# A three-stage fp32 transformer block: the output projection and the expert routing moved from a stage of their own into the attention loop

**Profiler page.** The page is one execution under the profiler, slowest core; times in us unless marked ns, Lnnn a source line. Parts: engine busy times, 40 slices in busy tenths (PEclk is TensorE's granted clock), DMA queues, the critical chain, the costliest instruction groups (busy, mean ns, idle before and its releaser), DMA issues. The chain is left out here.

```text
span 1991.5 us, 34084 instructions
## 1 busy us (share of the span) xinstructions
PE 1516.2 (76%) x8916; PEld 871.4 (44%) x8916; DVE 1291.8 (65%) x2087; ACT 1155.8 (58%) x1660; POOL 592.4 (30%) x607
## 2 busy tenths in 40 slices
PE   5885299999999899999999444555545999999923
PEld 3453133333333233333333123333334999999912
DVE  2335277777777677777777425454453888888757
ACT  3544188888878688888888401211122887887700
POOL 4232100000000000000000006666664677777710
PEclk8888599999999799999999755555655999999955
DMA  8433662114111411111000345555535555555489
GB/s 223 156 124 135 111 119 50 29 43 88 29 43 29 84 29 43 33 43 29 15 14 15 115 128 151 157 158 150 153 108 129 180 192 191 186 188 191 146 236 291
DMA packets 155064, 225.67 MB, mean 113 GB/s; under 512 B 30904, under 2 KB 130712, under 8 KB 154840
## 3 DMA queue, kind: packets, MB, share of 16 engines
q1 hardware_dynamic: 128680, 166.48, 30.2%
q0 software_dynamic: 18240, 45.24, 7.5%
q10 hardware_dynamic: 8064, 12.85, 2.0%
HBM read 110.19 MB, written 77.74 MB: 94 GB/s over the span
## 5 line engine op out<-in xcount | busy, mean ns | idle before, releaser
L953 DVE TENSOR_TENSOR sbias<-ps,bias 112x896 f32<-112x896 f32 x616 | 645.4, 1085 | 244.9 <-PE ps L1300 200.7
L761 ACT ACTIVATE prob<-sbias 112x896 f32<-112x896 f32 x616 | 575.5, 950 | 203.5 <-DVE sbias L953 183.2
L1300 PE MATMUL ps<-qst,kst 49*112 49x448 f32 x1568 | 313.8, 438 | 106.3 <-ACT prob L761 50.0
L1316 PE MATMUL ps<-prob,vst 112*32 112x448 f32 x3136 | 380.6, 558 | 3.6 <-DVE ob L939 2.4
L1300 PEld LDWEIGHTS ps<-qst,kst 49*112 49x112 f32 x1568 | 125.9, 173 | 463.6 <-DVE sbias L953 200.1
L677 POOL DMA_INDIRECT y_dram<-yv,xb x219 | 272.9, 1246 | 102.6 <-issue 76.6
L648 POOL DMA_DIRECT2D o_dram<-ob x56 | 30.3, 541 | 883.7 <-DVE ob L939 883.7
L666 POOL DMA_INDIRECT rows<-rw,idx x224 | 220.3, 983 | 154.8 <-issue 119.0
L1345 PE MATMUL ps<-on,pw_sb 128*128 128x448 f32 x112 | 92.7, 982 | 156.9 <-DVE on L1001 156.9
L1399 PE MATMUL ps<-x_r,w1c 128*128 128x384 f32 x584 | 168.4, 349 | 0.0
L1409 PE MATMUL ps<-h_r,w2c 128*128 128x384 f32 x584 | 167.5, 347 | 0.5 <-ACT yc L818 0.5
(11 more groups left out here) (186 smaller groups left out, 1853.1 us busy)
## 6 DMA issues: line engine op xcount, KB each, us to landing
w1c<-w1p SPq DMA_DIRECT2D x73, 512.0 KB
qst<-q_parts SPq DMA_DIRECT2D x168, 112.0 KB
xb<-rows SPq DMA_DIRECT2D x73, 193.5 KB, 2.6
q_parts<-qp SPq DMA_DIRECT2D x56, 224.0 KB, 2.0
o_dram<-ob POOLq DMA_DIRECT2D x56, 224.0 KB, 2.2
on<-o_dram SPq DMA_DIRECT2D x28, 448.0 KB
bc<-r_dram SPq DMA_DIRECT2D x56, 224.0 KB
yt<-y_dram SPq DMA_DIRECT2D x28, 448.0 KB, 7.9
```

The costliest lines, as they stand in the source:

```text
L761: nc.scalar.activation(prob[:, q % PSLOTS, 2 * hp:2 * hp + 2, :], src, ACT.Exp).then_inc(exp_done, 1)
L953: nc.vector.tensor_tensor(sbias[:, slot], ps[0:KC, BANKS[slot]:BANKS[slot] + 2, 0:QT], bias_rows(qt, r).unsqueeze(1).broadcast_to([KC, 2, ...
L1300: mm = nc.tensor.matmul(ps[0:KC, BANKS[slot] + e, 0:QT], kst[b][rows_e, pair, r * KC:(r + 1) * KC], qst[rows_e, qt, pair, :], start=True, ...
L1316: mm = nc.tensor.matmul(ps[j * VW:(j + 1) * VW, 4 + g, 0:QT], vst[b][:, r, GRP * g + j, :], prob[:, q % PSLOTS, j, :], start=(r == 0), sto ...
```

**Timings so far.**

| what | number |
|---|---|
| time, median of three | 1999.55 us |
| profiled execution: its own time / its span | 1993.19 us / 1991.5 us |
| TensorE (PE) busy | 1516.2 us, 76% |
| VectorE (DVE) busy | 1291.8 us, 65% |
| ScalarE (ACT) busy | 1155.8 us, 58% |
| GpSimd (POOL) busy | 592.4 us, 30% |
| granted TensorE clock, mean (1.0 is 2.4 GHz) | 0.848 |

**Reference program.**

```python
def attention(x):                       # x: layer-normed over channels
    q = (tokens(x) @ Wq)                # (4, 3136, 128), 8 heads of 16
    kv = layernorm(conv2x2_stride2(x) + sr_b) * ln_g + ln_b
    k, v = split(kv @ Wkv)              # 784 keys a batch
    attn = softmax(q @ k.T * 16**-0.5 + pos_emb[REL][:, :784])
    return (attn @ v) @ proj_w + proj_b
x = x + attention(_ln_c(x))
t = tokens(x)
def experts(xt):                        # xt: t, layer-normed over channels
    top_p, top_idx = top_k(softmax(xt @ Wr + br), 2)
    weights = top_p / top_p.sum(-1)
    xe = layernorm(xt) * ln_g[e] + ln_b[e]
    y[e] = gelu(xe @ W1[e] + b1[e]) @ W2[e] + b2[e]
    return sum(weights[k] * y[top_idx[k]] for k in (0, 1))
out = t + experts(_ln_t(t))
```

**Patch.** The third stage is gone as a stage. In the attention loop, which is now unrolled over 28 tiles and three more steps, a function `beside(n, p)` on VectorE and on ScalarE places a piece of the routing behind chosen pairs `p`: in step `n` tile `n-1` is divided by its sums and tile `n-2` is projected, added and turned; every second step two tiles are routed. The value sums stay in SBUF (`ob`), only the eight rows of sums go through DRAM and come back spread over the heads, and GpSimd multiplies. The value sums use one PSUM bank instead of two, and the freed bank (5) serves the projection, the turning, the logits and the places in turn. The bias of six pairs on TensorE and the list of those pairs stay. The queries of two tiles are held instead of seven. The split of the experts' weights moves into the first stage and goes to DRAM; W2 is read back to SBUF after the attention, and W1 is read from DRAM for each block (before: from SBUF). The operations that pick the experts of a token are the same as before. The diff, cut to its core; lines of the old third stage that are only taken out are left out:

```diff
-    o_dram = dram("o_dram", (NG, C, TOK), F32)
...
+    w1_dram = dram("w1_dram", (E, C, 2 * HID), F32)
+    w2_dram = dram("w2_dram", (E, 128, HC * 2 * C), F32)
...
-        qst = sb(mid, "qst", [128, NQ, HPT, QT], F32R)
+        qst = sb(mid, "qst", [128, 2, HPT, QT], F32R)
...
+            sp.dma_start(w1_sb[:], w1.rearrange("e c h -> c e h")).then_inc(w_src_in, 16)
+            sp.dma_start(w2_sb[:], w2.rearrange("e (j p) c -> p e j c", p=128)).then_inc(w_src_in, 16)
+            def store_q(i):
                 for u in range(U):
                     sp.wait_ge(ql_done, U * i + u + 1 + U)
                     for part in range(2):
                         sp.dma_start(q_parts[part, :, bass.ds((U * i + u) * QT, QT)], qp[:, part, u, :].bitcast(F32)).then_inc(qp_out[u], 16)
+            def store_weights(e):
+                sp.wait_ge(w_split, 4 * e + 4)
+                sp.dma_start(w1_dram[bass.ds(e, 1)].rearrange("e p n -> (e p) n"), w1s[:].rearrange("p w h -> p (w h)").bitcast(F32)).then_inc(w_out, 16)
+                sp.dma_start(w2_dram[bass.ds(e, 1)].rearrange("e p n -> (e p) n"), w2s[:].rearrange("p j w c -> p (j w c)").bitcast(F32)).then_inc(w_out, 16)
+            store_q(0)
+            with sp.Fori(1, NT // U) as i:
+                store_weights(i - 1)
+                store_q(i)
+            for e in range(NT // U - 1, E):
+                store_weights(e)
...
+            load_batch(0)
+            load_q(0, 0, q_in[0])
+            load_batch(1)
+            for n in range(NT + 2):
+                if n + 1 < NT:
+                    need(sp, qk_done, PPT * n)
+                    load_q((n + 1) % 2, n + 1, q_in[(n + 1) % 2])
+                if n < NT and n % NQ == 1 and NQ < n < NT - NQ:
+                    load_batch(n // NQ + 1)
+                m = n - 1
+                if 0 <= m < NT:
+                    need(sp, x2_done, m - 1)
+                    sp.dma_start(xr[:, m % V], x[:, m * QT:(m + 1) * QT]).then_inc(xr_in[m % V], 16)
+                    sp.wait_ge(o_done, NG * (m + 1))
+                    need(sp, r_out, 16 * (m - 1))
                     for g in range(NG):
...
+                        for j in range(GRP):
+                            row, to = j * VW + HD, (GRP * g + j) * (QT // 32)
+                            sp.dma_start(sums[to:to + QT // 32, m % V], ob[row:row + 1, m % V, g].rearrange("p (i c) -> p i c", c=32)).then_inc(sum_in, 16)
+                if m - 1 >= 0:
+                    sp.wait_ge(x2_done, m)
+                    sp.dma_start(x2_dram[:, (m - 1) * QT:m * QT], x2[:, (m - 1) % V]).then_inc(x2_out[(m - 1) % V], 16)
+                if 0 <= m < NT:
+                    sp.wait_ge(r_done, m + 1)
+                    sp.dma_start(r_dram[:, m * QT:(m + 1) * QT].rearrange("h (i c) -> h i c", c=32), sums[:, m % V]).then_inc(r_out, 16)
+                    sp.wait_ge(r_out, 16 * (m + 1))
+                    need(sp, on_done, NG * m)
+                    for g in range(NG):
+                        src = r_dram[g * GRP:(g + 1) * GRP, m * QT:(m + 1) * QT].unsqueeze(1).broadcast_to([GRP, VW, QT])
+                        sp.dma_start(bc[:, g], src).then_inc(bc_in, 16)
+            sp.wait_ge(pv_done, CPT * NT)
+            sp.wait_ge(w_out, 32 * E)
+            for e in range(E):
+                sp.dma_start(w2p[:, e].rearrange("p j w c -> p (j w c)").bitcast(F32), w2_dram[e]).then_inc(w2_in, 16)
...
-                sp.dma_start(w1c[:, s].rearrange("p w h -> p (w h)").bitcast(F32), w1p[:, bass.ds(e, 1)].rearrange("p e w h -> p (e w h)").bitcast(F32)).then_inc(w1_in[s], 16)
+                sp.dma_start(w1c[:, s].rearrange("p w h -> p (w h)").bitcast(F32), w1_dram[bass.ds(e, 1)].rearrange("e p n -> (e p) n")).then_inc(w1_in[s], 16)
...
+            def scale(m):
+                pool.wait_ge(bc_in, 16 * NG * (m + 1))
                 for g in range(NG):
...
+                    nc.gpsimd.tensor_tensor(ob[:, m % V, g], ob[:, m % V, g], bc[:, g], ALU.mult).then_inc(on_done, 1)
+            def scatter_rows(i):
+                need(pool, row_out, 16 * TOPK * VS * i)
                 for u in range(V):
...
+                    nc.gpsimd.tensor_copy(rw[:, u, :, :, C:ROW].bitcast(I32),
+                                          pair_no[:, (V * i + u) * SUB:(V * i + u + 1) * SUB, :].unsqueeze(3)).then_inc(pid_done, 1)
                 pool.wait_ge(idx_done, i + 1)
+                pool.wait_ge(row_done, VS * (i + 1))
+                pool.wait_ge(pid_done, V * (i + 1))
                 for u in range(V):
...
                     for a in range(SUB):
                         for k in range(TOPK):
                             nc.gpsimd.indirect_dma_start(
...
+                                rows, bass.IndirectOffsetOnAxis(ap=idx[:, u * SUB + a, k:k + 1], axis=0),
+                                rw[:, u, a, k, :], None).then_inc(row_out, 16)
+            for n in range(NT + 3):
+                if 1 <= n <= NT:
+                    scale(n - 1)
+                if routed(n) is not None:
+                    scatter_rows(routed(n))
...
+            def copy_tokens(m):
+                act.wait_ge(tr_done, m + 1)
+                need(act, row_done, VS * (m // V))
+                nc.scalar.activation(xt2[:, m % V].rearrange("p a c -> p (a c)"), ps[0:TT, 5, 0:SUB * C], ACT.Copy).then_inc(copied, 1)
+            def normalise(i, u, a):
+                need(act, row_out, 16 * TOPK * VS * i)
+                c = u * SUB + a
+                nc.scalar.activation(rw[:, u, a, :, 0:C], xt2[:, u, a].unsqueeze(1).broadcast_to([TT, TOPK, C]), ACT.Identity,
+                                     bias=small[:, 6, c:c + 1], scale=small[:, 5, c:c + 1]).then_inc(row_done, 1)
+            def beside(n, p):
+                if p == 20 and 2 <= n < NT + 2:
+                    copy_tokens(n - 2)
+                if n % 2 == 1 and n >= 3:
+                    i = (n - 3) // 2
+                    if p == 25:
+                        act.wait_ge(mv_done, 2 * i + 2)
+                        nc.scalar.activation(small[:, 0], mv[:, :, 1], ACT.Ln, bias=eps_k[0:TT]).then_inc(lnt_done, 1)
+                    if p == 26:
+                        act.wait_ge(lnt_done, i + 1)
+                        nc.scalar.activation(small[:, 1], small[:, 0], ACT.Exp, scale=-0.5).then_inc(rt_done, 1)
+                i = routed(n)
+                if i is not None:
+                    if p == 4:
+                        act.wait_ge(v2_done, i + 1)
+                        nc.scalar.activation(small[:, 3], small[:, 2], ACT.Ln, bias=eps_k[0:TT]).then_inc(ln2_done, 1)
+                    if p == 5:
+                        act.wait_ge(ln2_done, i + 1)
+                        nc.scalar.activation(small[:, 4], small[:, 3], ACT.Exp, scale=-0.5).then_inc(rt2_done, 1)
+                    if p == 9:
+                        act.wait_ge(scale_done, i + 1)
+                    if 9 <= p < 9 + VS:
+                        normalise(i, (p - 9) // SUB, (p - 9) % SUB)
+                    if p == 17:
+                        act.wait_ge(gap_done, i + 1)
+                        nc.scalar.activation(small[:, 10], small[:, 9], ACT.Exp).then_inc(ratio_done, 1)
+            for n in range(NT + 3):
                 for p in range(PPT):
...
+                    if n < NT:
+                        exps(n, p)
+                    beside(n, p)
...
+            def split_weights(e):
+                def of(a):
+                    return a[:, bass.ds(e, 1)]
+                need(dve, w_out, 32 * e)
+                nc.vector.tensor_scalar(w1s[:, 0], of(w1_sb).rearrange("p e h -> p (e h)"), fln[:, 0, bass.ds(e, 1)], None, ALU.mult).then_inc(w_split, 1)
+                nc.vector.tensor_copy(w2s[:, :, 0], of(w2_sb).rearrange("p e j c -> p (e j) c")).then_inc(w_split, 1)
+                dve.wait_ge(w_split, 4 * e + 2)
+                nc.vector.scalar_tensor_tensor(w1s[:, 1], of(w1_sb).rearrange("p e h -> p (e h)"), fln[:, 0, bass.ds(e, 1)],
+                                               w1s[:, 0].bitcast(F32), ALU.mult, ALU.subtract).then_inc(w_split, 1)
+                nc.vector.tensor_tensor(w2s[:, :, 1], of(w2_sb).rearrange("p e j c -> p (e j) c"), w2s[:, :, 0].bitcast(F32), ALU.subtract).then_inc(w_split, 1)
...
+            tokens(0)
+            dve.wait_ge(w_src_in, 32)
+            dve.wait_ge(f_in, 64)
+            split_weights(0)
+            with dve.Fori(1, NT // U) as i:
+                tokens(i)
+                split_weights(i)
+            for e in range(NT // U, E):
+                split_weights(e)
+            dve.wait_ge(fb_mm, 1)
+            dve.wait_ge(bt_in, 32)
+            nc.vector.tensor_tensor(b1t[:], b1t[:], ps[:, 7, 0:E * HC], ALU.add).then_inc(fb_done, 1)
+            nc.vector.tensor_tensor(wr_c[:], wr_sb[:], ps[:, 7, E * HC:E * HC + E], ALU.subtract).then_inc(wrc_done, 1)
...
+                need(dve, proj_done, n - 1)
```

(148 more changed lines are left out.)

436 lines of the change are left out of this document (118 added, 318 removed).

**Effect.** Faster: a run takes 5.9% less time than it did.

The changed kernel takes 1889.07 us (median of four, 1873.83 to 1910.45), against 2000.99 us for the kernel before in the same rounds. The ratio is 0.9414 (95% interval 0.9352 to 0.9477), and the gain of 112 us is little more than half of the 202 us that were forecast. Its four executions spread by 2%, and they stand in the order of their mean granted clock: 1873.83 us at 0.860, 1885.08 at 0.850, 1893.06 at 0.845 and 1910.45 at 0.836. It lies more than 1.5% above the fastest, so it counts as slow and is left out of the ratio.

A forecast was written before the change was run, and what follows sets the result against it. The prediction took attention as close to bound by TensorE at full clock and the routing stage as bound by nothing for long. Its sum was 1999.55 - 415 + 118 + 60 + 35 = 1798 us, range 1745 to 1855 us.

The forecast's parts named there:

- The stage that went: Routing between attention and experts, at half clock and bound by nothing for long: its removal takes 415 us off the path.
- The work added to the attention: In each attention tile, routing pieces on TensorE and delayed pairs add 4.2 us, 36.3 instead of 32.1, times 28: 118 us.
- The forecast's 32.1 us for a tile: Attention of the kernel before: a tile takes 32.1 us at full clock, from ten tiles in 321 us.
- the forecast's 3.5: TensorE in an attention tile: 2.4 us for projection and logits at full clock, some 1.1 us for turning and counting.
- The idea that VectorE and ScalarE would take their pieces in their idle time: Attention: about 5 us a tile on VectorE and 3 us on ScalarE fit into idle time but delay the pairs behind.
- The granted clock: Attention, close to bound by TensorE at full clock; added projection and logits were priced at full clock, 2.4 us a tile.
- The forecast's term for the attention: Attention tiles grow by 4.2 us each over 28 tiles, 118 us in all.
- The wait for the sums: Attention: a late transfer of the sums, placed in the in-order streams, could stall the pairs; no size of its own.
- a way to the other side: Attention: misplaced pieces stall the pairs; at 12 us or more extra a tile, about 2015 us; chance of slower 0.02.
- The drain: After attention, the last two tiles' routing runs alone: 16 scatters 20 us, small steps and transfers some 40, together 60 us.
- The first stage: Ahead of the keys: weight split, 4 MB read and 8 MB written, and 33 small products in series add 35 us.
- W1 read from DRAM: Expert blocks: reading W1 from DRAM moves the same bytes for each block and was taken as neutral.

**Why the forecast had the direction and not the size.**

**The stage that went (forecast -415 us, measured -410).** The routing stage ran at half clock with no engine bound, from the last copy of the value sums at 1120.1 us to the first expert block at 1530.2 us. All of it left the path, and this is the cause of the gain. What came back is +210 us in the attention (forecast 118), +42 us in the first stage (35) and 74 us of drain (60). So of the 119 us by which the profiled execution misses the forecast gain, 92 are the attention's.

**The work added to the attention (forecast 4.2 us a tile, measured 2.9).** At full clock a tile takes 34.0 instead of 31.05 us. The forecast's 32.1 us for a tile of the kernel before is a mean over ten tiles with the change of batch among them. TensorE's new groups over the attention of the changed kernel:

```profile
L1350 PE MATMUL ps<-ob,pw_sb 128*128 128x448 f32 x105 | 51.0, 609 | 0.0
L1368 PE MATMUL ps<-wr_c,x 128*112 128x8 f32 x208 | 23.0, 246 | 0.0
L1359 PE MATMUL ps<-ident,x 128*112 128x128 f32 x104 | 17.8, 296 | 0.0
```

With the counting they are 107 us of TensorE, 3.8 a tile, part of it at half clock, and close to the forecast's 3.5. The idea that VectorE and ScalarE would take their pieces in their idle time held in the tiles at full clock, and TensorE was idle for 72 us of the attention against 77 us before.

**The granted clock (forecast: full, measured 0.85 on average). This is the step that failed, and the main cause of the missing gain.** The forecast's term for the attention, 4.2 us a tile or 118 us, took the durations of the routing stage "at full clock" and had no term for the attention losing that clock. TensorE's busy share rose from 91% to 93%, and it lost the clock: 329 us of the attention at half clock against 35. A line through the 27 tile times and their time at half clock gives 33.9 us plus 0.45 us per us at half clock. So the 305 us between the first and the last tile cost 137 us and the added work 78 us; less the 11 us that the kernel before loses at a change of batch, this is the 204 us by which these tiles grew together (such a line meets the sum by construction; its slope is what the tiles show). The unchanged products say the same without the line: those with the values went from 558 to 640 ns each, and the four unchanged groups of products took 125 us more in all (their busy times overlap a little). In the profiled execution of the changed kernel with wide logits and a later reciprocal, both told below, the attention takes 1010 us, close to the 1003 us that the forecast's term gives on top of the measured 885, though 149 us of it are still at half clock.

What set the drops off was tested. In the changed kernel, 11 of 27 drops begin within 3.6 us of the start of a burst of eight logit products of 8 columns, 1.74 us long, in which TensorE loads weights nearly all the time (1.68 of 1.70 us) and shows as busy. With the logits exchanged for two products of 448 columns, 1.67 us long, all 11 were gone, the time at half clock fell to 185 us, and the kernel took 1858.08 us instead of 1889.07. The same narrow burst put into the kernel before, with nothing else changed, made it 2036.95 us at the median (2015.08 to 2052.64) instead of 2006.44 us, and in the profiled execution dropped the clock after 7 of 12 bursts; a burst of 448 columns and 1.76 us there gave 2016.10 us (2009.40 to 2021.90) and no such drop. Whether the few columns or the weight loads of the narrow burst matter was not separated, and 16 of the 27 drops are not behind such a burst. The Trainium skill, page "TensorE: Matmul & The Clock Gate", section "Part 1: The HAM clock gate", says that "the default state is throttled, and activity releases the throttle". By that rule the clock falls where TensorE goes quiet, and the trace of the kernel before agrees: inside its attention it loses the full clock once, for 21 us from 676 us on, where TensorE was idle for 3.25 us at a change of batch:

```profile
677.72 1.46 PE L1300 MATMUL ps<-qst,kst 49*112 49x448 f32 x6 [3.25 <-issue]
```

The runs here add a case in which TensorE shows no idle time and the clock falls all the same.

**The wait for the sums (forecast as a way to the other side, measured: real and smaller).** A late transfer of the sums was named as something that could stall the pairs, and the forecast's sum had no term for it. VectorE did stand before the reciprocal for 48 us in the attention, and the bias additions with it. With the wide logits the wait was 54.6 us; taking the reciprocal six pairs later as well left 4.5 us of it and took the kernel from 1858.08 to 1824.16 us. What makes the sums late is the issue of their eight small transfers, which takes the SyncE queue 6.3 us in a tile of the attention and in the drain alike:

```profile
1106.41 6.34 SPq L480 DMA_DIRECT2D sums<-ob  x8
...
1372.71 6.33 SPq L480 DMA_DIRECT2D sums<-ob  x8
```

On the profile page of the changed kernel, the chain of work that ended last spends 5% of the span in this issue and 2% in the transfers.

The copies of the value sums also waited for TensorE, 76 us in all on VectorE, since one PSUM bank holds both halves; before, they never waited. What these waits cost by themselves was not tried. On top of both edits, spreading ScalarE's normalisations gave the same time (1828.41 us), and doubling VectorE's choosing operations gave 1838.00 us with a spread of 41 us, so the trigger of the drops that remain (149 us at half clock) is open.

**The drain (forecast 60 us, measured 74).** The chain was right, the scatters were under-counted. Not 16 but 32 of them stand at the end, 1.24 us each with their issue: 40 us instead of the forecast's 20, while the rest took 35 us instead of 40. The first 16 stand behind the multiplication of the last tile in GpSimd's order, for which GpSimd waited 29.30 us; those of the last two tiles then wait until these are out. GpSimd in the changed kernel:

```profile
1390.62 2.21 POOL L659 TENSOR_TENSOR ob<-ob,bc 128x448 f32<-128x448 f32 x2 [29.30 <-DMA bc<-r_dram]
1392.78 0.33 POOL L664 COPY rw<-pair_no 112x8 int32<-112x8 int32 x2
1393.93 0.98 POOL L672 DMA_INDIRECT rows<-rw,idx  x1 [0.82 <-POOL rw L664]
...
1414.91 0.34 POOL L664 COPY rw<-pair_no 112x8 int32<-112x8 int32 x2 [1.43 <-DMA rows<-rw,idx]
1419.77 0.94 POOL L672 DMA_INDIRECT rows<-rw,idx  x1 [4.51 <-ACT rw L781]
...
1438.37 0.94 POOL L672 DMA_INDIRECT rows<-rw,idx  x1 [0.30 <-issue]
```

**The first stage (forecast +35 us, measured +42).** Half of it comes at once: the second group of tiles is normalised 21 us later, at 63.64 instead of 42.83 us, while the 4 MB of weights are read. In the changed kernel GpSimd and the SyncE queue show this:

```profile
63.64 4.40 POOL L617 TENSOR_TENSOR xn<-xm,rs 128x448 f32<-128x448 f32 x4 [40.32 <-ACT rs L721]
...
22.76 0.88 SPq L384 DMA_DIRECT2D w_sb<-in_w  x1
23.68 29.15 SPq L390 DMA_DIRECT2D q_parts<-qp  x8
```

The eight stores of queries, issued right behind that read, hold the queue for 29.15 us, where the later groups take 7.3 us. That the order of these transfers is the cause was not tried.

**W1 read from DRAM (forecast neutral, measured neutral).** The blocks and the last stage take 462.1 instead of 461.3 us.

**What to carry to other kernels.**

When a slow stage is folded into a stage that runs TensorE at full clock, price what the pieces do to the granted clock and not only their length: look for groups of products with few columns and many weight loads, and try the operand order that streams the long side, or keep them out of the dense loop. Here that order was worth 31 us, without the step that turns the result back, whose price was not measured. In the trace, compare the mean time of an instruction that did not change (here 558 against 640 ns) and the granted clock of the stretch, before blaming any wait. And put the consumer of a small transfer behind a pair by which the transfer has landed, its issue counted in: here six pairs made 34 us.

**What was not expected of the hardware.**

TensorE can show 5.00 us busy in every 5 us and lose the full clock all the same: after sixteen instructions of 8 columns (1.74 us) the granted clock went from 1.00 to 0.50 for 10 us, after four of 448 columns (1.76 us), put at the same place in the kernel before as such a narrow burst, it stayed at 1.00. The response is not the same each time: 11 of 13 such bursts in the changed kernel and 7 of 12 in the kernel before were followed by a drop. With it goes a time that varies for fixed work: four executions of the changed kernel spread over 36.6 us and follow their mean clock, 0.860 to 0.836.
